# Finding each edge's source row by rank instead of through a map in DRAM, in a graph network on one core

**Trace summary.** How to read it: one execution, slowest core, us unless ns; L and a number is a source line. 1 busy time by engine, 2 the same in 40 slices (tenths; PEclk the granted TensorE clock), 3 DMA queues, 4 the chain that set the end, 5 groups by cost and what they waited for, 6 DMA issues and landing times. The chain is left out here.

```text
span 3494.7 us, 52351 instructions
## 1 busy us (share of the span) xinstructions
PE 2444.3 (70%) x14280; PEld 1880.5 (54%) x14280; DVE 1940.1 (56%) x9381; ACT 1620.6 (46%) x3560; POOL 1517.0 (43%) x1577
## 2 busy tenths in 40 slices
PE   3676667679677777777776768867787776785553
PEld 2455555557555555555554545555555555565452
DVE  4443333347556555555665656655566666786543
ACT  1344344347445444444652435633455444585442
POOL 3454544450444444444125552255523454315555
PEclk7888888789888788788887889978899887897766
DMA  3454433345333333333444556445664433344332
GB/s 81 72 138 107 118 102 103 107 119 154 104 84 104 94 91 104 94 94 100 71 107 123 164 165 183 130 126 159 170 187 117 120 118 110 118 125 143 114 117 67
DMA packets 618804, 410.87 MB, mean 118 GB/s; under 512 B 141048, under 2 KB 548703, under 8 KB 618523
## 3 DMA queue, kind: packets, MB, share of 16 engines
q1 hardware_dynamic: 567915, 331.18, 34.7%
q0 software_dynamic: 50176, 75.81, 8.1%
q10 hardware_dynamic: 432, 0.60, 0.1%
HBM read 213.57 MB, written 195.34 MB: 117 GB/s over the span
## 5 line engine op out<-in xcount | busy, mean ns | idle before, releaser
L1079 POOL DMA_INDIRECT er<-u,gi x588 | 565.4, 962 | 779.8 <-DMA hs_d<-er 294.2
L430 PE MATMUL bank<-x1T,ws_s 128*128 128x512 f32 x392 | 250.8, 727 | 223.3 <-ACT xT L455 206.1
L1061 POOL DMA_INDIRECT er<-in_x,gi x196 | 187.3, 956 | 459.8 <-DVE eri L598 260.4
L542 DVE TENSOR_TENSOR zb<-bank,x 128x512 f32<-128x512 f32 x196 | 134.5, 686 | 425.4 <-issue 323.6
L1040 POOL DMA_INDIRECT er<-in_x,gi x196 | 189.7, 968 | 348.4 <-DVE eri L598 199.9
L447 PE MATMUL bank<-h1T,ws_s 128*128 128x512 f32 x392 | 262.8, 759 | 95.6 <-ACT h1T L467 35.9
L489 ACT ACTIVATE ob<-zb,fbias,ri 128x128 f32<-128x128 f32 x784 | 320.5, 481 | 11.3 <-DMA out_rows<-ob 11.3
L1093 POOL DMA_INDIRECT out_rows<-hT,logit_c x196 | 192.9, 984 | 256.2 <-issue 247.0
L765 DVE SCALAR_TENSOR_TENSOR g1T<-bseg,g1T,bank 128x128 f32<-128x128 uint8 x567 | 196.6, 347 | 184.1 <-remote 93.1
L1768 DVE CUSTOM_DVE_ANT_0 junk<-bank,er 128x129 f32<-128x129 f32 x588 | 136.3, 287 | 250.0 <-issue 196.9
L418 PE MATMUL bank<-w2a_s,xT 128*128 128x128 f32 x1568 | 233.9, 290 | 33.6 <-issue 25.4
(11 more groups left out here) (242 smaller groups left out, 5803.4 us busy)
## 6 DMA issues: line engine op xcount, KB each, us to landing
xr<-in_x SPq DMA_DIRECT2D x196, 256.0 KB
u<-e SPq DMA_DIRECT2D x196, 256.0 KB
out_rows<-ob SPq DMA_DIRECT2D x196, 256.0 KB
hs_d<-er SPq DMA_DIRECT2D x147, 256.0 KB
u<-r SPq DMA_DIRECT2D x98, 256.0 KB
hr<-hs_d SPq DMA_DIRECT2D x98, 256.0 KB
bseg<-seg_d SPq DMA_DIRECT2D x147, 128.0 KB
msg_d<-mrow SPq DMA_DIRECT2D x49, 256.0 KB
```

The source lines that it names most:

```text
L430: nc.tensor.matmul(bank[0][:, :], ws_s[:, 0, :], x1T[:, k, :], start=True, stop=True).then_inc(pe_h1, 1)
L1079: gp.indirect_dma_start(er[:, k, j, 0:D], None, U[l], bass.IndirectOffsetOnAxis(gi[:, k, j:j + 1], 0)).then_inc(ag_in[k], 16)
```

**Timings so far.**

| what | value |
|---|---|
| time, median of 3 | 3494.53 us (3483.28 to 3510.02) |
| the profiled execution's own time | 3496.51 us |
| its span | 3494.7 us |
| PE, DVE, ACT, POOL busy | 70%, 56%, 46%, 43% |
| DMA packets under 512 B | 141048 of 618804 |
| indirect transfers on POOL, lines 1040, 1044, 1061, 1063 | 196 each |

**Computes.**

```python
m = concatenate([h[src], w], axis=1)
tmp = relu(m @ W1.T + b1)
h_N = segment_sum(tmp, dst, N_NODES)
h1 = relu(concatenate([h, h_N], axis=1) @ W2.T)
x = layernorm(x + h1)
for l in range(3):                       # on x, relu after layers 0 and 1
    logits = sum(q[dst] * k[src], -1) / sqrt(128)     # softmax per destination
    h = segment_sum(alpha[:, None] * v[src], dst, N_NODES) + h @ Ws[l] + bs[l]
out = layernorm(x + h)
```

**Modification.** The map is gone. The destinations are sorted, so a source node's slot is found by rank: ACT counts in how many of the 196 chunks the first destination lies below the node (a Sign with a sum), DVE turns the count into a chunk number, POOL gathers that chunk's 128 destinations (512 B, from `table_d`), and DVE compares them with the node and sums the matching place. Two chunks of edges (a pair) are done in every edge step, 98 steps in all, in the source and the destination stage. All indices are loaded once and stay on the chip, so `found_d`, `srcslot_d` and the per-tile index loads go. The bias split, which ran before the first node tiles, and the segment order move to later places in the source stage; the scatter index moves into the destination stage. The node tiles are spread anew: one in every source and destination step (before: none in one of four source steps, two in one of four destination steps), eight fewer in the last layer, eight more in the output stage.

```diff
 def src_nodes(i):
-    return 0 if 0 <= i < NT and i % 4 == 3 else 1
+    return 1
 def dst_nodes(i):
-    return 2 if 0 <= i < NT and i % 4 == 1 else 1
+    return 1
...
-    return [i for i in range(FIRST, LAYER_END[l]) if i < 0 or i % 3 != 2]
+    return [i for i in range(FIRST, NT - 2) if i < 0 or i % 3 != 2]
...
+OUT_STEPS_AT = [i for i in range(4, NT + B_LAST) if i % 2 == 0]
...
@@ sync engine, before and in the source stage
+sp.dma_start(src_all..., xsrc_idx.rearrange("t p j -> p t j")).then_inc(s_src, 16)
...
+sp.dma_start(dst_all..., xdst_idx.rearrange("t p j -> p t j")).then_inc(s_dst, 16)
-sp.dma_start(map_d.rearrange("(p n) o -> p (n o)", p=125), minus[0:125, :]).then_inc(s_mapset, 16)
+sp.dma_start(table_d[0:1, :], minus[0:1, :]).then_inc(s_table, 16)
...
-sp.wait_ge(g_in[k], slot_count(0, t - 4, k, 4, 64))
-sp.dma_start(gi[:, k, :], xsrc_idx[bass.ds(t, 1)].rearrange("o p j -> p (o j)")).then_inc(i_in[k], 16)
@@ sync engine, destination stage and layers
-sp.dma_start(gi[:, k, :], xdst_idx[bass.ds(t, 1)]...).then_inc(gi_in[k], 16)
-sp.dma_start(gm[:, k, :], xsrc_idx[bass.ds(t, 1)]...).then_inc(gi_in[k], 16)
...
-sp.dma_start(found_d[bass.ds(t, 1)]..., found[:, k, :]).then_inc(f_out[k], 16)
...
-    sp.dma_start(logit_c..., found_d.rearrange("t p j -> p t j")).then_inc(s_fd, 16)
-    sp.dma_start(srcslot_d.rearrange("t p j -> p t j"), idx_all...).then_inc(s_fo, 16)
...
-                        if t >= 2:
-                            slots_in(t, k)
@@ GpSimd
-                    for j in range(J):
-                        gp.indirect_dma_start(map_d, ...idx_all[:, c]..., slot_all[:, c], ...).then_inc(m_out[k], 16)
-            wait_all(gp, src_end)
...
-                        gp.indirect_dma_start(found[:, k2, j:j + 1], None, map_d, ...gm...).then_inc(tg_in[k], 16)
+            def rank_rows(r):
+                k = r % RANK_RING
+                if r == 0:
+                    gp.wait_ge(s_table, 32)
+                gp.wait_ge(chunk_ready, r + 1)
+                if r >= RANK_RING:
+                    gp.wait_ge(rank_read, r - RANK_RING + 1)
+                settle(gp)
+                for j in range(PAIR):
+                    c = slice(PAIR * r + j, PAIR * r + j + 1)
+                    gp.indirect_dma_start(found_rows[:, k, j, :], None, table_d, bass.IndirectOffsetOnAxis(chunk_i[:, c], 0)
+                                          ).then_inc(rank_in[k], 16)
+            for t in range(NT):
+                if t >= 4:
+                    gp.wait_ge(s_e[0], count(0, t - 4))
+                    gp.wait_ge(s_v[0], (t - 4) * 5 + 1)
+                    settle(gp)
+                edge_rows_in(t, x, src_all, g_in)
+                if t >= 2:
+                    rank_rows(t - 2)
...
@@ ScalarE, in every source and destination step with on(0)
+            def chunk_counts(r):
...
+                for j in range(PAIR):
+                    c = PAIR * r + j
+                    op = nc.scalar.activation(compared[:, j, :], chunk_first[:, :], ACT.Sign, scale=-1.0, bias=src_f[:, c:c + 1],
+                                              accum_out=chunk_n[:, r % 4, j:j + 1])
+                op.then_inc(chunk_counted, 1)
@@ VectorE, at the end of every source and destination step: place_in_chunk(i - 4), then chunk_index(i - 1)
+            def chunk_index(r):
+                dve.wait_ge(chunk_counted, r + 1)
+                nc.vector.tensor_scalar(chunk_i[:, PAIR * r:PAIR * (r + 1)], chunk_n[:, r % 4, :], 0.5, NC / 2, ALU.mult, ALU.add
+                                        ).then_inc(chunk_ready, 1)
+            def place_in_chunk(r):
+                dve.wait_ge(rank_in[r % RANK_RING], 16 * PAIR * (r // RANK_RING + 1))
...
+                for j in range(PAIR):
+                    c = PAIR * r + j
+                    op = nc.vector.scalar_tensor_tensor(matched[:, j, :], found_rows[:, r % RANK_RING, j, :], src_f[:, c:c + 1],
+                                                        place[:, :], ALU.is_equal, ALU.mult, accum_out=within[:, c:c + 1])
+                op.then_inc(rank_read, 1)
@@ VectorE, source stage (SRC_FIRST is -7)
                 if i == SRC_FIRST + 2:
-                    segment_order()
-                if i == SRC_FIRST + 4:
-                    scatter_index()
                     attr_split()
-                if i == SRC_FIRST + 5:
+                if i == SRC_FIRST + 4:
                     w1b_split()
+                if i == SRC_FIRST + 5:
+                    last_edges()
+                    bias_split()
+                if i == SRC_FIRST + 6:
+                    rank_constants()
+                if i == 2:
+                    segment_order()
...
```

More of the change, by code:

```diff
@@ L30 @@
 ATTRS = 4
+PAIR = 2
+RANK_RING = 3
 TERMS = 9 * ATTRS
@@ L193, in gnn_program @@
         seg = phase("seg", [P, 4, J, 2, P], U8)
-        found = phase("found", [P, 2, J])
         idx_all = phase("idx_all", [P, NC], I32)
         slot_all = phase("slot_all", [P, NC])
+        src_all, dst_all = phase("src_all", [P, NC], I32), phase("dst_all", [P, NC], I32)
+        src_f = phase("src_f", [P, NC])
+        chunk_first = phase("chunk_first", [P, NC])
+        chunk_i = phase("chunk_i", [P, NC], I32)
+        chunk_n = phase("chunk_n", [P, 4, PAIR])
+        within = phase("within", [P, NC])
+        place = phase("place", [P, P])
+        found_rows = phase("found_rows", [P, RANK_RING, PAIR, P])
+        compared = phase("compared", [P, PAIR, NC], BF16)
+        matched = phase("matched", [P, PAIR, P], BF16)
         shared.close()
@@ L247, in final_rows @@
             return hT[:, t * T:(t + 1) * T].rearrange("p (j f) -> p j f", j=J)
-        minus = ob.rearrange("p a j f -> p (a j f)")[:, 0:800]
+        minus = ob.rearrange("p a j f -> p (a j f)")[:, 0:P]
         bank = [pb(f"bank{k}") for k in range(8)]
-        s_w, s_b, s_seg, s_mapset, s_id = (sem(n) for n in ("s_w", "s_b", "s_seg", "s_mapset", "s_id"))
+        s_w, s_b, s_seg, s_table, s_id = (sem(n) for n in ("s_w", "s_b", "s_seg", "s_table", "s_id"))
+        s_src, s_dst, s_firsts = sem("s_src"), sem("s_dst"), sem("s_firsts")
+        firsts_ready, chunk_counted, chunk_ready, rank_read, slot_ready = (
+            sem(n) for n in ("firsts_ready", "chunk_counted", "chunk_ready", "rank_read", "slot_ready"))
+        rank_in = [sem(f"rank_in{k}") for k in range(RANK_RING)]
         s_wn, s_slots = sem("s_wn"), sem("s_slots")
@@ L266, in gnn_program @@
         block = ctx.enter_context(nc.Block())
[L268 to L313, removed]
         def edge_node_steps(step, first, last, nodes_from, nodes):
@@ L397, in h3 @@
                     t, k = i - 6, (u - 6) % 2
+                    if t == 0:
+                        pe.wait_ge(bias_ready, 1)
                     pe.wait_ge(act_h2T, count(0, t))
@@ L627, in edge_rows @@
             return a[bass.ds(t * T + base, T), :].rearrange("(j p) f -> p j f", p=P)
-        i_in = [sem(f"i_in{k}") for k in range(4)]
         seg_in = [sem(f"seg_in{k}") for k in range(4)]
@@ L648, in gnn_program @@
         s_e, s_a, s_v = ([sem(f"S_{w}{n}") for n in range(m)] for w, m in (("pe", 7), ("act", 6), ("dve", 1)))
-        gi_in = [sem(f"gi_in{k}") for k in range(4)]
         tg_in = [sem(f"tg_in{k}") for k in range(4)]
@@ L662, in gnn_program @@
         masks_ready, cross_in, s_lanes = sem("masks_ready"), sem("cross_in"), sem("s_lanes")
+        bias_ready = sem("bias_ready")
         consts_ready, ord_ready, scat_ready, s_scout = (sem(n) for n in ("consts_ready", "ord_ready", "scat_ready", "s_scout"))
-        s_fd, s_fc, s_fo, s_wt = (sem(n) for n in ("s_fd", "s_fc", "s_fo", "s_wt"))
+        s_wt = sem("s_wt")
         s_fin = [sem(f"s_fin{k}") for k in range(2)]
@@ L687, in gnn_program @@
         src_end = ([(q[k], in_slot(2, k, 1)) for q in S_out for k in range(2)]
-                   + [(m_out[k], in_slot(4, k, 1, 64)) for k in range(4)]
-                   + [(s_lanes, 176), (s_scout, 16), (s_segout, 48)])
-        dst_end = [(q[k], in_slot(2, k, 1)) for q in (e1_out, f_out) for k in range(2)] + [(act_hT, NT)]
+                   + [(s_lanes, 176), (s_segout, 48), (s_table, 32)])
+        dst_end = [(q[k], in_slot(2, k, 1)) for q in (e1_out,) for k in range(2)] + [(act_hT, NT), (s_scout, 16)]
         def layer_end(l):
@@ L716, in out_steps @@
                 on = [0 <= i - s < NT for s in range(-8, 20)]
-                if i % 2 or n >= DENSE_TILES + 10:
+                if i not in OUT_STEPS_AT or n >= DENSE_TILES + 10:
                     step(i, i % UNROLL, lambda s: on[s + 8], (0, 0, lambda s: False))
@@ L883, in dst_step @@
                 node_load(sp, *node)
+                if i == 2:
+                    sp.wait_ge(scat_ready, 1)
+                    sp.dma_start(scat_d.rearrange("t p j -> p t j"),
+                                 idx_all[:, :].rearrange("p (t j) -> p t j", j=J)).then_inc(s_scout, 16)
                 if on(-2):
                     t, k = i + 2, (u + 2) % 4
```

(180 more changed lines are left out.)

80 lines of the change are left out of this document (34 added, 46 removed).

**Effect.** Change in run time: -9.3%.

| | before | after |
|---|---|---|
| time, median of 10 runs | 3491.74 us (3478.86 to 3510.02) | 3165.92 us (3154.54 to 3188.84) |
| ratio | | 0.907 (95% interval 0.9043 to 0.9096) |
| span of the profiled execution | 3494.7 us | 3174.4 us |
| PE, DVE, ACT, POOL busy | 70%, 56%, 46%, 43% | 75%, 63%, 53%, 42% |
| mean granted clock of PE | 0.839 | 0.874 |

The kernel is 326 us faster. The stretches of the kernel after that answer to the earlier trace rows, in the same columns: the start, four source steps, four destination steps, 100 us at the end of the last layer, and the output stage.

A forecast was written before the change was run, and what follows sets the result against it. No engine was taken to bound the edge stages; in-order waits from engine to engine set the step. Savings of 75 us less 35 us of added work gave -40 us, so 3455 us, range 3395 to 3525.

The forecast's parts named there:

- POOL was not the limit, so most of this is off the path: Edge stages: removing 196 one-word scatters of 0.99 us on POOL, as many lookups and index loads mostly saves no time.
- the node tiles' moves between the two edge stages cancel: Edge stages: node tiles going from destination to source steps were claimed to change nothing in sum.
- The work added on ACT and DVE: Edge steps: added compares, 98 steps x about 0.8 us on each engine, 80 us, somewhat under half exposed: +35 us.
- The start: Kernel start: bias split and segment order run on DVE before the first node tiles, small stores clog the queue: -25 us.
- The move of eight node tiles from the last layer to the output stage: End of last layer, DVE busy 82%, to output stage, DVE and PE busy 52% and 54%: -25 us.
- The seam to the destination stage: Before the destination stage: the lookup's store held back the first destination gathers; removing it gives -10 us.
- The round trip through DRAM before layer 0: Before the first layer: the lookup's round trip through DRAM lies on the path; removing it gives -15 us.
- The feared loss: Source stage: gather lead falls from about three steps to one, PE waits 2 us per step: about 3560 us; slower 0.18.

**Why the prediction was wrong.**

The forecast was 3455 us; the kernel takes 3165.92 us. The direction was right, the forecast gain (40 us) eight times too small. The kernel is faster mainly because each of its 98 edge steps starts two indirect transfers fewer on POOL: 225 us of the 326 go when two are put back.

**"POOL was not the limit, so most of this is off the path" is the step that failed, and its miss is the main cause of the outcome.** The change takes two indirect transfers out of POOL's eight per edge tile, in 98 steps, and the sum had no term for them: it listed what was removed as off the path, and left the 196 new row lookups on POOL out of what was added. With two useless one-word transfers put back per step, the changed kernel took 3391.27 us, 225 us more: 76.8 us in the source stage and 135.6 us in the destination stage. With the row lookups left out as well, so with four transfers per tile, it took 3016.90 us. The destination steps do not wait for POOL's time: two fills on POOL of the same length as the two transfers (1.257 us each), behind the row in 36 of the 49 steps, left the destination stage at 571.6 us after 566.9. They wait for the transfers: in 42 of 42 steps read, ACT's idle time ends 1.17 to 1.35 us after the row's last transfer, and DVE's 1.06 to 1.24 us in 36 of them; with two one-word transfers put into the row, ACT's ends 1.46 to 1.65 us after the last of these, in 38 of 38 steps. The forecast judged POOL by its busy share, 43% on average and 46 to 51% in these stages. The page before held the hint: much of DVE's and ACT's idle time was put down to "remote" and "issue", to no engine that the profile could name, as in this line (after the bar: busy us, mean ns of one; then idle us and what ended most of it):

```profile
L455 ACT ACTIVATE xT<-bank 128x512 f32<-128x512 f32 x196 | 116.6, 595 | 288.3 <-remote 171.1
```

**That the node tiles' moves between the two edge stages cancel was wrong too.** In the old kernel alone the even spread made it 59 us slower (destination stage -87.4 us, source stage +120.9 us). In the new one, undoing it cost 87 us: the destination stage loses 74.4 us, and the source stage gets nothing back. So the spread pays only with the shorter rows.

**The work added on ACT and DVE was priced well and its exposure badly.** The forecast put 0.4 us on a compare on ACT and 0.35 us on one on DVE, and counted 35 of 80 us. The trace shows 0.461 us and 0.33 us. At equal nodes and equal transfers the destination stage is 1.7 us longer the new way (702.5 after 700.8), with the compares added and some loads and stores left out, so next to nothing of them is exposed there (for the source stage no run tells); the idle time of both engines before the row's end has room for them.

**The smaller terms.** The start gained 28.9 us (forecast 25). The move of eight node tiles from the last layer to the output stage was forecast at 25 us, and the layers and the output stage together gave 26.1 us (+10.8 and -36.9). The seam to the destination stage, where a store was to have held the gathers, gained nothing (+1.5 us; forecast -10); PE, with node tiles, was busy 74.5 of its 90.7 us before. The round trip through DRAM before layer 0 gave 5.1 us (forecast 15). None of these four was tried by itself, so their causes are not shown.

**The feared loss did not come.** The strongest case against the change was that a gather in the source stage would wait for the row lookup of an earlier tile. Its price was added up wrongly: 2 us in each of 49 steps and the exposed rest of DVE's work, 45 us, on top of the forecast make 3598 us and not 3560. POOL does wait for each rank in the source stage: 460.9 us of idle time before the lookups end with DVE's chunk number. The source step became shorter all the same, 695.2 us for the stage after 735.6, with twelve more node tiles in it.

What stays open: why a signal is late while a row runs. Which one is late, the trace's records of semaphore updates show, though the profile's views name the releaser "remote": it is PE's. In one destination step of the changed kernel six signals of PE come between 1011.60 and 1011.98 us, 1.1 to 1.5 us after the recorded end of the row's last transfer, while the matmuls that send the first three are recorded as ended at 1007.51, 1008.34 and 1008.78 us. In 42 of 42 steps the signal of the transposes that ACT waits for comes 1.15 to 1.33 us after the row's last transfer, and 1.7 to 4.5 us after their own recorded end. What holds these signals back is not shown. The source stage's change is also not split in full: at eight transfers and even nodes it takes 772.0 us the new way and 856.5 us the old way. PE's busy time differs by 18.5 us there (568.1 and 586.6 us, at granted clocks of 0.86 and 0.81); whether the rest of those 84.5 us lies with the scatters into the map or with the moved setup work was not tried.

**What to carry to other kernels.**

Count the indirect transfers that a step starts, and look at what follows their row's end, before calling the engine that starts them idle; here each pair of them cost 2.4 to 2.8 us of a destination step on a queue that was busy about half the time. Where two engines resume within 0.2 us of each other and the profile names "remote" for both, look for a third queue whose work ends at a fixed distance before. Work added in such a gap can be nearly free (here 1.7 us of a stage of 700), and the balance of other work between the stages has to be tried again once the gap is shorter.

**What the runs showed of the hardware that was not expected.**

Indirect transfers started by POOL hold up engines that have no wait on them. In the 42 destination steps of the changed kernel between 900 and 1400 us, ACT went on 1.17 to 1.35 us after the last transfer's recorded end in all, and DVE 1.06 to 1.24 us in 36 (0.24 to 0.96 us in the other six); with fills behind the transfers it was 1.29 to 1.46 and 1.17 to 1.34 us, in 32 steps each, while POOL was still filling. What they wait for is PE's signals, which came up to 4.5 us after the recorded end of the transposes that send them. The Trainium skill, page "SBUF — State Buffer", section "Who interferes with whom", says that VectorE and GpSimd contend through an exclusive lock on the ports that they share. The rows here do not agree with that as the cause: ACT is held as DVE is, and a fill on POOL of 1.257 us holds neither.

A Sign with a sum on ACT (128x196, 0.461 us and 0.204 us to read the sum) needed no table load of its own among Relu, Copy and the roots: the trace has 34 table loads before and 30 after.
